# Attention with its instruction order written out in full, and another rule for choosing the next TensorE work

### Which function is being tuned?

```python
xn = _layernorm(x)
s = _L0_attn_ref(xn, w_qkv, b_qkv, w_dense, b_dense)
g = _silu(_L0_ffn_ref(xn, W, b, A, Bmat, LiMEs))
x = x + s * g
# in _L0_attn_ref, after rotary embedding of q and k:
bmask = (kb <= qb) & ((qb - kb < 16) | ((kb + 1) % 8 == 0))   # blocks of 64
scores = einsum('bqhd,bkhd->bhqk', q, k) / 32
scores = where(mask, scores, finfo.min)
ctx = einsum('bhqk,bkhd->bqhd', softmax(scores), v)
out = einsum('bsh,oh->bso', ctx, w_dense) + b_dense
```

### What was edited?

The body is no longer looped: the schedule runs once over all 8 pairs, and each engine's program is that order written out, with waits on constants. The slots of the probability tiles and of the added tiles go round their rings over the whole order instead of repeating in each pass. The rule that picks TensorE's next work (`choose`) is new. It takes maxima or scores, whichever the lead asks for, unless they would wait for a free bank by more than 60 ns while the products of a unit are ready (or unless 4 units are ready); once in the 32-wide work it takes all of that which is ready. The number of banks that maxima and scores may hold goes from 3 and 5 to 4 and 3, the lead of the maxima from 8000 to 6000 columns, and an addition on GpSimd is placed in the order when its buffer is free instead of right behind the scores. The matmuls, exponentials, reductions and additions themselves stay as they are.

```diff
-MAXRING, SCORERING = 3, 5
+MAXRING, SCORERING = 4, 3
...
-PASSES = GROUPS // 2 - 1
-BATCH, LEAD, ROW_DELAY = 1, 8000, 2
-SOON, MOST, SWITCH, FEW, LONE = 50.0, 99, 100.0, 200.0, 1500.0
-LAGS = (3, 2)
+PAIRS = GROUPS // 2
+BATCH, LEAD, ROW_DELAY = 1, 6000, 2
+SOON, MOST, SPARE, PATIENCE, LONE = 60.0, 4, 2000, 300.0, 500.0
...
-        self.add_room = [0.0] * ADDRING
+        self.adding, self.begun, self.ended, self.add_room = [], 0, 0, 0.0
...
-        if self.score < limit["score"]:
+        if self.score < PAIRS * QH * self.U:
...
-            if last < self.score // QH:
+            if last < self.score // QH and (not group[2] or self.sum in self.add_done):
...
     def choose(self, options):
-        now = {k for k, ready in options.items() if ready <= self.pe + SOON}
-        waiting = sum(1 for n in range(self.value, self.score // QH) if self.unit_done[n] + AFTER_OTHERS <= self.pe)
-        late = self.taken < self.scored * sum(self.columns) / self.span + self.ahead
-        stuck = "scores" not in options
+
+        wide = [k for k in ("bank", "scores") if k in options]
+        if len(wide) == 2:
+
+            ahead = self.taken - self.scored * sum(self.columns) / self.span - self.ahead
+            if ahead >= SPARE or ahead >= 0 and self.dve > self.act:
+                wide.reverse()
+            if options[wide[0]] > max(self.pe, options[wide[1]]) + SOON:
+                wide.reverse()
+        narrow = [k for k in ("row", "values", "sums") if k in options]
+        ready = [k for k in narrow if options[k] <= self.pe + SOON]
+        if not wide:
+            return ready[0] if ready else min(narrow, key=lambda k: options[k])
         if self.narrow:
-            for k in ("row", "values", "sums"):
-                if k in now:
-                    return k
-        wide = [k for k in (("bank", "scores") if late else ("scores", "bank")) if k in now]
-        if "row" in now and (stuck or not wide):
+            return ready[0] if ready else wide[0]
+        if "row" in ready:
             return "row"
-        if wide and not (waiting >= MOST or stuck and "values" in now and "bank" not in now):
-            return wide[0]
-        if "values" in now and (waiting >= BATCH or stuck):
+        wait = max(0.0, options[wide[0]] - self.pe)
+        waiting = sum(1 for n in range(self.value, self.score // QH) if self.unit_done[n] + AFTER_OTHERS <= self.pe + SOON)
+        if "values" in ready and (waiting >= MOST or wait > (SOON if waiting >= BATCH else PATIENCE)):
             return "values"
-        cost = {}
-        for k, ready in options.items():
-            extra = 0 if (k in ("row", "values", "sums")) == self.narrow else SWITCH
-            if not stuck:
-                extra += FEW if k == "values" and waiting < BATCH else LONE if k == "sums" else 0
-            cost[k] = max(ready, self.pe) + extra
-        return min(cost, key=lambda k: cost[k])
+        return ready[0] if ready and wait > LONE else wide[0]
...
-                self.ops.append(("add", a))
-                self.pool = max(self.pool, self.exps[-1] + SETTLE, self.add_room[0] + SETTLE if j == 0 else 0.0)
-                self.pool += ADD_FIXED + ADD_COLUMN * width
+                users = [n - i + x for x in (members[:2] if j == 0 else (m,))]
+                self.adding.append((a, g, j == 0, j == len(adds) - 1, width, self.exps[-1], users))
+        self.add_up()
+
+    def add_up(self):
+
+        while self.adding:
+            a, g, first, last, width, ready, users = self.adding[0]
+            if first:
+                if self.begun - self.ended == ADDRING:
+                    return
+                self.begun += 1
+                self.pool = max(self.pool, self.add_room + SETTLE)
+            self.adding.pop(0)
+            self.ops.append(("add", a))
+            self.pool = max(self.pool, ready + SETTLE) + ADD_FIXED + ADD_COLUMN * width
+            if last:
                 self.add_done[g] = self.pool
-                for x in members[:2] if j == 0 else (m,):
-                    k = n - i + x
-                    self.left[k] -= 1
-                    self.room[k] = max(self.room[k], self.pool)
+            for k in users:
+                self.left[k] -= 1
+                self.room[k] = max(self.room[k], self.pool)
...
-    def run(self, limit):
-
-        self.ops = []
-        while any(v < limit[k] for k, v in self.positions().items()):
-            self.step(limit)
+    def run(self):
+
+        options = self.options()
+        while options:
+            self.step(options)
+            options = self.options()
         self.end_chunks(now=True)
         return self.ops
...
-def attention_order():
...
-    prologue = free.run(cut)
-    user = [list(u) for u in free.user]
-    for p in range(PASSES):
-        body = shifted(free.run(free.after(cut, p + 1)), free, p)
...
-    ahead, one_pass, behind = attention_order()
     plan = Schedule()
+    order = plan.run()
     UNITS, BANKS, SUMS, ADDS, ROWS = plan.U, plan.N, plan.sums, plan.adds, 2 * NCH
     SCORES, NSUMS, NADDS = QH * UNITS, plan.G, len(plan.adds)
-    PAIRS = GROUPS // 2
-    PROB_SLOT = ring_slots(UNITS, PROBRING)
-    ADD_SLOT = ring_slots(len(plan.added), ADDRING)
...
-            def section(r, ops, reload):
-                for o in ops:
-                    if o[0] == "row":
-                        place_row(r, o[1])
-                        if isinstance(r, int) and r == 0 and o[1] == 0:
-                            load_group(sp, 1, 0)
-                    elif o[0] == "split":
-                        if o[1] or not isinstance(r, int):
-                            store(r, o[1] - 1)
-                    elif o[0] == "context" and reload and o[1] % NCH == NCH - 1:
-                        q = o[1]
-
-                        sp.wait_ge(values_done, r * UNITS + first_unit(q + 1))
-                        load_group(sp, q % ROWS // NCH, r + (q // ROWS + 1))
-
             load_group(sp, 0, 0)
-            section(0, ahead, False)
-            load_first_weights(sp)
-            with sp.Fori(0, PASSES) as r:
-                section(r, one_pass, True)
-            section(PASSES, behind, False)
-            store(0, PAIRS * ROWS - 1)
+            for o in order:
+                if o[0] == "row":
+                    place_row(o[1])
+                    if o[1] == 0:
+                        load_group(sp, 1, 0)
+                    if o[1] == ROWS - 1:
+                        load_first_weights(sp)
+                elif o[0] == "split" and o[1]:
+                    store(o[1] - 1)
+                elif o[0] == "context" and o[1] % NCH == NCH - 1 and o[1] // ROWS + 1 < PAIRS:
+
+                    sp.wait_ge(values_done, first_unit(o[1] + 1))
+                    load_group(sp, o[1] % ROWS // NCH, o[1] // ROWS + 1)
+            store(PAIRS * ROWS - 1)
...
-            def exponentials(r, n, at):
+            def exponentials(n, at):
                 unit, h = divmod(n, QH)
                 if h == 0:
-                    before = prob_before(unit)
-                    if before >= 0 or not isinstance(r, int):
-                        act.wait_ge(values_done, r * UNITS + before + 1)
+                    before = unit - PROBRING
+                    if before >= 0:
+                        act.wait_ge(values_done, before + 1)
                         adds, sums = freed_by(before)
                         if adds is not None:
-                            act.wait_ge(units_added, r * NADDS + adds)
+                            act.wait_ge(units_added, adds)
                         if sums is not None:
-                            act.wait_ge(summed, r * NSUMS + sums)
+                            act.wait_ge(summed, sums)
                 columns = BLK * unit_of(unit)[3][2]
-                act.wait_ge(score_full, r * SCORES + n + 1)
-                nc.scalar.activation(probs[PROB_SLOT[unit % UNITS]][:, h, 0:columns], banks[at][:, 0:columns],
+                act.wait_ge(score_full, n + 1)
+                nc.scalar.activation(probs[unit % PROBRING][:, h, 0:columns], banks[at][:, 0:columns],
                                      ACT.Exp, scale=SM_SCALE).then_inc(prob_done, 1)
...
+                    before = pair * NADDED + g - ADDRING
+                    if before >= 0:
+                        pool.wait_ge(summed, before // NADDED * NSUMS + plan.added[before % NADDED] + 1)
...
-            def section(r, ops):
-                seen = set()
-                for o in ops:
-                    if o[0] == "bank":
-                        pair, s = o[1] // BANKS, plan.banks[o[1] % BANKS][0]
-                        if (pair, s) not in seen:
-                            seen.add((pair, s))
-
-                            pe.wait_ge(qk_loaded[s], LOADS * r + LOADS * (pair + 1))
-                        max_bank(r, o[1], o[2], o[3])
-                    elif o[0] == "row":
-                        max_row(r, o[1], o[2], o[3])
```

(203 more changed lines are left out.)

46 lines of the change are left out of this document (16 added, 30 removed).

### What does the profiler show before the change?

How to read it: one execution, slowest core, us unless ns; L and a number is a source line. 1 busy time by engine, 2 the same in 40 slices (tenths; PEclk the granted TensorE clock), 3 DMA queues, 4 the chain that set the end, 5 groups by cost and what they waited for, 6 DMA issues and landing times. The chain is left out here.

```text
span 2913.7 us, 62120 instructions
## 1 busy us (share of the span) xinstructions
PE 2756.2 (95%) x19826; PEld 1275.8 (44%) x19826; DVE 2175.7 (75%) x4733; ACT 1472.4 (51%) x3234; POOL 1706.5 (59%) x696
## 2 busy tenths in 40 slices
PE   6999999949999999999999999999998799999998
PEld 4555555513444444444443444444443344444443
DVE  7787878668888787787887887877882676667874
ACT  3333333225666566666666666656666333333332
POOL 0333333326889787897887898878988222222222
PEclk9999999969999999999999999999999899999999
DMA  7444443250410221122022112201200333356554
GB/s 258 160 142 148 148 148 119 100 94 15 148 28 25 44 47 17 36 43 43 11 47 44 26 27 44 47 17 37 43 17 8 118 117 103 130 220 216 211 216 177
DMA packets 141473, 264.89 MB, mean 91 GB/s; under 512 B 16945, under 2 KB 58033, under 8 KB 139218
## 3 DMA queue, kind: packets, MB, share of 16 engines
q1 hardware_dynamic: 118098, 210.29, 26.2%
q10 hardware_dynamic: 23040, 50.34, 4.7%
HBM read 152.83 MB, written 107.48 MB: 89 GB/s over the span
## 5 line engine op out<-in xcount | busy, mean ns | idle before, releaser
L1395 ACT ACTIVATE probs<-bank 128x512 f32<-128x512 f32 (+6 forms) x2368 | 969.9, 493 | 474.9 <-PE bank L1554 466.6
L1363 POOL TENSOR_TENSOR added<-probs 128x2048 f32<-128x2048 f32 (+3 forms) x176 | 606.1, 3448 | 209.1 <-ACT probs L1395 193.1
L1445 DVE CUSTOM_DVE_ANT_0 bank<-bank,mask_wide 128x512 f32<-128x512 f32 (+3 forms) x1024 | 579.1, 615 | 186.0 <-PE bank L1528 180.2
L1554 PE MATMUL bank<-q_stack,k_stack 97*128 97x512 f16 (+6 forms) x2368 | 680.3, 327 | 20.7 <-issue 9.0
L1366 POOL TENSOR_TENSOR added<-added,probs 128x2048 f32<-128x2048 f32 (+2 forms) x208 | 664.1, 3193 | 34.5 <-ACT probs L1395 21.0
L1528 PE MATMUL bank<-k_stack,q_stack 96*128 96x512 f16 (+4 forms) x2560 | 634.1, 313 | 34.8 <-DMA v_slot<-v_parts 33.7
L1450 DVE TENSOR_REDUCE partial<-bank 128x1 f32<-128x512 f32 (+2 forms) x896 | 551.3, 662 | 142.4 <-PE bank L1528 141.9
L2118 PE MATMUL bank<-w_first,mats 128*128 128x512 f16 x2304 | 512.5, 381 | 22.9 <-DVE mats L1972 17.5
L1566 PE MATMUL bank<-probs,v_slot 128*32 128x512 f32 (+6 forms) x4736 | 485.8, 498 | 18.6 <-issue 18.2
L1833 POOL TENSOR_TENSOR result<-tile,shared 128x512 f32<-128x512 f32 x128 | 166.9, 1309 | 473.6 <-DVE tile L1983 235.9
L848 POOL TENSOR_TENSOR rotated<-by_cos,by_sin 128x512 f32<-128x512 f32 x80 | 138.4, 1730 | 414.5 <-DVE by_sin L1096 414.5
(11 more groups left out here) (157 smaller groups left out, 3120.6 us busy)
## 6 DMA issues: line engine op xcount, KB each, us to landing
q_stack<-q_parts SPq DMA_DIRECT2D x96, 256.0 KB, 8.9
xin<-x ACTq DMA_DIRECT2D x32, 512.0 KB, 7.1
ctx_parts<-scaled SPq DMA_DIRECT2D x64, 256.0 KB, 2.5
quarters<-ctx_parts SPq DMA_DIRECT2D x32, 512.0 KB, 4.1
dense_parts<-result ACTq DMA_DIRECT2D x64, 256.0 KB, 2.9
quarters<-xt_parts SPq DMA_DIRECT2D x32, 512.0 KB, 6.2
shared<-dense_parts SPq DMA_DIRECT2D x32, 512.0 KB, 4.8
shared<-x SPq DMA_DIRECT2D x32, 512.0 KB, 6.4
```

Of the source, the lines that this page charges most:

```text
L1363: nc.gpsimd.tensor_tensor(dst, of(members[0]), of(m), ALU.add).then_inc(units_added, 1)
L1395: nc.scalar.activation(probs[PROB_SLOT[unit % UNITS]][:, h, 0:columns], banks[at][:, 0:columns], ACT.Exp, scale=SM_SCALE).then_inc(prob_do ...
L1445: last = nc.vector.tensor_tensor_reduce(src[:, i, :], src[:, i, :], mask_wide[:, PSUM_BANK - w:PSUM_BANK], 1.0, LOWEST, ALU.add, ALU.max, ...
L1554: last = nc.tensor.matmul(o, a, b, start=(m == 0), stop=(m == len(mms) - 1), skip_group_check=True)
```

### How long did it take before?

| what | value |
|---|---|
| time, median of 3 | 2915.44 us (2914.59 to 2916.34) |
| profiled execution, its own time | 2915.39 us |
| its span | 2913.7 us |
| TensorE (PE) busy | 2756.2 us, 95% |
| VectorE (DVE) busy | 2175.7 us, 75% |
| GpSimd (POOL) busy | 1706.5 us, 59% |
| ScalarE (ACT) busy | 1472.4 us, 51% |
| instructions | 62120 |
| instruction queues, bytes moved | 3.01 MB and 1.24 MB |
| PE idle in attention, waits put down to "issue" | 18.2 us ahead of L1566, 9.0 us ahead of L1554 |

### What was predicted before the run?

The prediction took attention to be bound by TensorE's work plus its gaps. Removing the loop's turns was counted as 47 us, with the new rule adding little, giving 2868 us, from 2840 to 2900.

### Faster or slower?

The kernel now needs 2.3% less time.

| what | before | after |
|---|---|---|
| time, median | 2915.02 us (2914.06 to 2916.34, 4 runs) | 2848.86 us (2847.97 to 2851.67, 4 runs) |
| ratio | | 0.9774, 95% interval 0.9757 to 0.9791 |
| span of the profiled execution | 2913.7 us | 2846.2 us |
| instructions | 62120 | 53115 |
| steps from wide work to 32-wide work on TensorE | 401 | 488 |

What follows compares the result with a forecast made beforehand.

Steps and rivals of the forecast that it cites:

- TensorE bounds attention, and only its work and gaps count: Attention: TensorE busy 24.5 to 25 of every 25 us mid-pass, other engines with room; time is its work plus gaps.
- A turn of the loop costs 5.2 us of idle time and 3.5 us of lost clock: Between attention's seven passes: removing six turns of 8.7 us saves 52 us, counted as 47.
- the two allowances between 52 and 47 us: Loop turns: one turn has low clock half as long; a few us of idle time may come back elsewhere.
- The new rule moves work but adds little: TensorE's order in attention: steps to products cost about 0.1 us, may move by a hundred; 20 us with the way back.
- start and tail stay: Start and tail of attention: claimed to stay as they were.
- The smaller lead: Lead of the maxima in attention: claimed to be worth a microsecond or two.
- The rival: Attention's products: some 250 more visits at 0.2 us, new bank waits, eating the 47 us; about 2925 us; slower 0.06.

### Why was the prediction nearly right in the sum and wrong in one of its terms?

The kernel was predicted at 2868 us, between 2840 and 2900, and took 2848.9 us: 66 us faster, where 47 were forecast. The main cause of the gain is that TensorE's program no longer turns back: the old order, instruction for instruction, with its seven passes written out instead of looped, took 2872.0 us, 44 us less than before.

**TensorE bounds attention, and only its work and gaps count.** Right. After the change the large groups of matmuls leave it idle for 0.9 us between 900 and 2000 us, and the time followed its gaps.

**A turn of the loop costs 5.2 us of idle time and 3.5 us of lost clock, 52 us for six, counted as 47.** Right in mechanism: 44 us were measured with all engines written out and 47.5 us with TensorE alone. All six turns together show 31.1 us of idle time (two stops at each turn) and 18.8 us of lost clock, 49.9 us. With the passes written out, the stretches from 945 to 995 us went from 44.6 to 49.8 busy us and from a granted clock of 0.93 to 1.00, and the period went from 200.6 to 193.0 us. Of the two allowances between 52 and 47 us, the first, that one turn has the low clock for half as long, was right. The second, that a few us of idle time would come back elsewhere, had the right size partly by luck. With TensorE alone written out at most 2.4 us of the 49.9 came back, and the sums waited for GpSimd's additions for 2.4 us between 900 and 2000 us, as before; with all five engines written out they waited 7.8 us. So the end of the stalls does not make these waits longer; what does is open. Two causes that would look alike were told apart: with a loop of three turns and two passes in each, most passes still counted their waits from a register, and the time was 2878.6 us, so the register waits are not the cost; and with the loop written out on TensorE alone the time was 2867.8 us, so the stalls are TensorE's own and not those of engines that free its banks. What is not a constant is the price of one turn: 7.6 us each with six turns, about 3.4 us each with two, where only one stall stood at each (both against the kernel with all engines written out).

The waits are put down to "issue" or to another engine, and the instruction queues say what kind they are: with TensorE alone written out, one of the two moved 157 packets instead of 184, and each of the twelve stops before the change ended 1.3 to 1.9 us after the end of a packet on that queue. So TensorE waited for its own program. The Trainium skill, Runtime: NRT & Kernel Launch, "Instruction fetch mechanics", has this as a rule: a taken branch to a place that is not among the pages at hand forces a fetch of the target page before the engine can go on. The trace agrees with that rule, with 3.0 us before the first product after the turn; the second stop, 20 us later, is read from the trace.

**The new rule moves work but adds little, within 20 us either way for the number of steps.** This is the step that failed. It was sized by one effect, the price of a step from wide to 32-wide work, and that was about right: the steps went from 401 to 488, each with some 0.1 us on the way in (97 ns on average over the middle pairs). But the rule also decides how long wide matmuls wait for a free bank, and that went unpriced. Summed over the six middle pairs, spacings between wide matmuls that exceed their streaming time (columns at 2.4 GHz) by over 30 ns come to 34.1 us in the old order written out and to 15.4 us in the changed kernel, and the waits for GpSimd's additions, 7.8 us between 900 and 2000 us, are gone. In the old order 31.2 of the 34.1 us end with a release by VectorE or ScalarE that came after the matmul ahead had started, so they are waits for a bank. Such waits are too short to stand in the list of waits, and a busy share of 99% (197.9 of the 200 us from 1000 us on) hides them, since the recorded time of a matmul (0.38 us) is longer than its turn in the stream (0.22 us). Against these gains stand the 87 more steps. The net over the whole kernel is 23 us: the changed kernel took 2848.9 us and the old order written out 2872.0 us.

Of these 23 us, 13.9 lie in the six middle pairs (period 193.0 to 190.7 us). The second pair starts 7.3 us earlier, at 857.4 instead of 864.7 us, and the last one takes 5.1 us longer up to its last product, with the last sums then ending 5.4 us sooner; about 2 us lie behind attention. So "start and tail stay" held for the tail's sum but not for the start. The smaller lead was not tried by itself.

**The rival: many more visits, and new waits because scores may hold only 3 banks, about 2925 us.** It didn't come about, but new waits did appear where only the bank numbers were changed. With the old rule and the new bank numbers (4 for maxima, 3 for scores), written out, the kernel took 2902.8 us, 28 us more than with the old numbers, with as many steps (488) as the changed kernel and 21 us of waits for GpSimd's additions between 900 and 2000 us. With the new rule and the old numbers it took 2876.3 us. Only both together reach 2848.9 us. That the pair works together is shown; which of the new rule's three parts (the choice, the lead, the placing of additions) does it was not tried.

### What carries over to other kernels?

Where a hardware loop encloses the engine that bounds a stage, compare one stretch at the turn with the same phase of a written-out pass, and add the idle time and the lost clock: here that gave 52 us for six turns, and writing out that one engine alone brought 47.5. A wait that is put down to another engine can still be the same stall: look whether an instruction packet ends just ahead of the restart. When an order is made by a rule, don't price a new rule by its switches alone: measure the spacing of back-to-back matmuls against their streaming time, as waits of under 0.1 us add up unseen below a busy share near 100%. And change a rule and the numbers it works with together: each alone was worth nothing or cost 28 us here, and together they brought 26.

### What did the runs show of the hardware that was not expected?

- A turn back in TensorE's program stalled it twice: about 3 us at the turn and about 2.1 us some 20 us later. Eleven of the twelve stalls were followed by a short stretch at the lower clock (mean granted clock 0.93 over 25 us at the first turn). With a loop body of twice the length one stall stood at each turn, of 2.8 and of 2.4 us, and one of the two left the clock at 1.00; a shorter one of 0.8 to 1.6 us came some 120 us into each run through the body.
- All of these stalls ended 1.2 to 1.9 us after the end of a packet on TensorE's instruction queue, also where the list of waits names VectorE or ScalarE.
- VectorE, ScalarE, GpSimd and SyncE can turn back for nothing here: with their loops kept and TensorE's written out, the kernel took 2867.8 us, against 2872.0 us with all written out.
- Waits that count from a loop register cost TensorE at most about 0.8 us in a pass of 193 us: with two passes in each turn of the loop, the passes without a turn took 193.0 to 193.9 us, against 193.0 with all written out.
